# A four-layer pipelined kernel: stack rows dealt across SBUF, scratch doubled, the write of v moved to ScalarE's queue, and a new order of steps

**Profile.** One profiled execution on the slowest core, in us unless ns is written; L12 is line 12 of the kernel. 1 busy time (PEld: TensorE's weight loads), 2 busy tenths in 40 slices (PEclk: granted clock), 3 DMA queues, 4 the chain that ended last, 5 costly groups with the idle time before them and its releaser, 6 DMA issues.

```text
span 898.6 us, 14775 instructions
## 1 busy us (share of the span) xinstructions
PE 700.2 (78%) x5100; PEld 552.5 (61%) x5100; DVE 597.0 (66%) x1429; ACT 449.5 (50%) x897; POOL 410.0 (46%) x601
## 2 busy tenths in 40 slices
PE   3335657878989898989898889898979796967773
PEld 2324535466868676857686767576868584745462
DVE  4875456668888686868696878695869595626020
ACT  0103313547475656565657575656575656553630
POOL 3202020205564555554546565545555464434754
PEclk8558757889999899989999999898999998979866
DMA  5100666666667567574848485849393939390000
GB/s 180 59 0 13 66 76 67 75 68 75 69 86 77 79 68 86 67 88 53 101 53 103 52 103 59 96 48 108 36 118 37 106 36 107 37 106 3 12 12 12
DMA packets 298170, 60.57 MB, mean 67 GB/s; under 512 B 237352, under 2 KB 293616, under 8 KB 298096
## 3 DMA queue, kind: packets, MB, share of 16 engines
q1 hardware_dynamic: 298096, 59.63, 54.2%
HBM read 38.38 MB, written 20.97 MB: 66 GB/s over the span
## 4 chain that ended last, share of the span: by engine, by line
PE 30%; DMA 23%; DVE 19%; SPq 12%; issue 8%; POOL 4%; ACT 2%; POOLq 0%; DVEq 0%; ACTq 0%
DMA qk_scratch<-qk_part 13%; DMA kT<-qk_scratch 9%; SPq L418 7%; PE pA L590 7%; PE pB L606 6%; DVE nmax L1236 5%; SPq L446 4%; PE pC L707 4%; PE pO L658 3%; PE pS L632 2%; PE pA L529 2%; DVE spec L1080 2%; PE pC L729 1%; POOL hid_lo L1445 1%; PE pS L682 1%
## 5 line engine op out<-in xcount | busy, mean ns | idle before, releaser
L1236 DVE TENSOR_REDUCE nmax<-pB 128x2 f32<-128x512 f32 x256 | 167.9, 678 | 87.5 <-PE pB L606 86.5
L862 ACT ACTIVATE pt<-pS 128x512 f32<-128x512 f32 x256 | 149.1, 602 | 75.0 <-PE pS L632 74.0
L606 PE MATMUL pB<-kT,qT 96*128 96x256 bf16 x512 | 104.0, 306 | 51.5 <-DMA kT<-qk_scratch 48.0
L632 PE MATMUL pS<-qT,kT 98*128 98x256 bf16 x512 | 97.0, 294 | 25.7 <-DMA qT<-nmaxT 20.0
L1422 POOL TENSOR_TENSOR hsum<-hsum,hsq 128x512 f32<-128x512 f32 x48 | 63.5, 1322 | 95.8 <-ACT hsq L902 95.8
L606 PEld LDWEIGHTS pB<-kT,qT 96*128 96x128 bf16 x512 | 42.4, 107 | 87.3 <-DMA kT<-qk_scratch 52.5
L1417 POOL TENSOR_TENSOR hh<-hr 128x512 f32<-128x512 f32 x64 | 68.4, 1069 | 40.7 <-ACT hr L890 40.7
L707 PE MATMUL pC<-x3T,w1T 128*128 128x256 f32 x256 | 81.4, 343 | 5.0 <-ACT hr L890 2.7
L1445 POOL TENSOR_TENSOR hid_lo<-hh,hid 128x512 fp32r<-128x512 f32 x64 | 81.8, 1278 | 1.3
L632 PEld LDWEIGHTS pS<-qT,kT 98*128 98x128 bf16 x512 | 45.2, 105 | 58.9 <-DMA qT<-nmaxT 21.0
L707 PE MATMUL pC<-x3T_lo,w1T 128*128 128x256 f32 x256 | 74.0, 315 | 0.0
(11 more groups left out here) (175 smaller groups left out, 1754.4 us busy)
## 6 DMA issues: line engine op xcount, KB each, us to landing
qk_scratch<-qk_part SPq DMA_DIRECT2D x48, 256.0 KB, 6.5
qT<-qk_scratch SPq DMA_DIRECT2D x96, 128.0 KB, 4.5
kT<-qk_scratch SPq DMA_DIRECT2D x96, 128.0 KB, 5.4
xa<-in_x SPq DMA_DIRECT2D x16, 256.0 KB, 5.1
v_scratch<-qkv SPq DMA_DIRECT2D x16, 256.0 KB, 5.8
v_heads<-v_scratch SPq DMA_DIRECT2D x16, 256.0 KB, 5.8
out_y<-y SPq DMA_DIRECT2D x16, 256.0 KB, 5.4
pt<-in_wfc SPq DMA_DIRECT2D x1, 1024.0 KB, 7.3
```

What stands on the lines that cost most here:

```text
L606: ins = pe.matmul(pB[h % 2][:, s * T:(s + 1) * T], qT[k][0:STACK, u * P:(u + 1) * P], kT[k][0:STACK, h * T:(h + 1) * T], start=True, stop= ...
L632: ins = pe.matmul(pS[h % 2][:, s * T:(s + 1) * T], kT[k][:, u * P:(u + 1) * P], qT[k][:, h * T:(h + 1) * T], start=True, stop=True)
L862: act.activation(pt[:, (h // 4) % 2, h % 4].rearrange("p s n -> p (s n)"), pS[h % 2][:], ACT.Exp, scale=HD ** -0.5).then_inc(S["probs"], 1)
L1236: dve.tensor_reduce(nmax[:, h * SIDES:(h + 1) * SIDES], pB[h % 2][:].rearrange("p (s k) -> p s k", s=SIDES), AX.X, ALU.max, negate=True).t ...
```

**Starting point.**

| | us |
|---|---|
| median of three runs | 904.76 |
| the profiled execution | 901.82 |
| its span (first to last instruction) | 898.6 |
| PE busy | 700.2 (78%) |
| DVE busy | 597.0 (66%) |
| ACT busy | 449.5 (50%) |
| POOL busy | 410.0 (46%) |
| mean granted TensorE clock | 0.886 of full speed |

**Task.**

```
x = LN(x + attention by FFT: q = x Wq, kv = x Wkv, FFT over 16 channels of each head,
                             normalise, cumulative sum over tokens, product, inverse FFT, Wo)
x = LN(x + gated experts:    8 experts, gate from a normalised projection, argmax, low-rank update)
x = LN(x + softmax attention with 16 heads of 16 channels over 256 tokens)
x = LN(x + MLP 256 -> 1024 -> 256 with ternary weights, relu squared, RMS norm)
```

**Modification.** Four things change.

- **Rows dealt out.** The destination of a read-back is no longer 16 neighbouring partitions (`r*16 .. r*16+15`) but every sixth one (`r, r+6, .., r+90`). `qT` and `kT` are permuted alike, so the product is the same sum.
- **Scratch doubled.** `qk_scratch` has two halves, by the batch's parity. `g_out_0` waits for the reads of two batches back, and `g_first`, `g_mid` and `g_low` wait for the former *write* of their own part in place of its reads.
- **`g_v_out` moves from SP to ACT**, which issues it on its own queue.
- **A new order of steps** on all five engines.

The diff, with two lines of the old table and two of the new one:

```
 ORDER = (
...
-    "g_out_1:+1 w_load:+1 w_load_fc:+1 b_rows:+1 g_in_0:+1 g_out_2:+1 w_load_proj:+1 g_in_1:+1 g_in_2:+1 "
-    "p_load c_store:+1 g_v_in:+1 g_out_0 g_v_out "
...
+    "g_in_0:+1 g_out_2:+1 g_in_1:+1 w_load:+1 w_load_fc:+1 g_in_2:+1 c_store:+1 g_v_in:+1 g_out_0 p_load "
+    "b_rows w_load_proj:+1 g_out_1 "
...
-    scratch = nc.dram_tensor("qk_scratch", [3, 2 * T * D], BF16).ap()
+    scratch = nc.dram_tensor("qk_scratch", [2, 3, 2 * T * D], BF16).ap()
...
                 if n == 0:
                     sp.wait_ge(S["first_done"], nth(i, PER["first_done"], 1))
                     apart(sp)
-                    if has(i):
-                        sp.wait_ge(S["qk_in"], before(i, PER["qk_in"]))
+                    if has(i, 2):
+                        sp.wait_ge(S["qk_in"], before(i, PER["qk_in"], back=2))
...
-                sp.dma_start(scratch[n].rearrange("(u p n) -> p u n", p=P, n=2 * HD),
+                sp.dma_start(scratch[k, n].rearrange("(u p n) -> p u n", p=P, n=2 * HD),
...
-                            sp.dma_start(dst[r * HD:(r + 1) * HD, :].rearrange("d (h n) -> d h n", h=HEADS),
-                                         scratch[n].rearrange("(w h d n) -> w d h n", w=2, h=HEADS, d=HD)[w]
+                            sp.dma_start(dst[r:STACK:PARTS, :].rearrange("d (h n) -> d h n", h=HEADS),
+                                         scratch[k, n].rearrange("(w h d n) -> w d h n", w=2, h=HEADS, d=HD)[w]
                                          ).then_inc(S["qk_in"], 16)
-
-            def g_v_out(i, k):
-                sp.wait_ge(S["qkv_sb"], nth(i, PER["qkv_sb"], 3))
...
             def g_first(i, k):
                 act.wait_ge(S["qkv_sb"], nth(i, PER["qkv_sb"], 3))
                 if has(i):
-                    act.wait_ge(S["qk_in"], before(i, PER["qk_in"]))
+                    act.wait_ge(S["hi_out"], before(i, PER["hi_out"]))
...
             def g_mid(i, k):
                 act.wait_ge(S["rest_done"], nth(i, PER["rest_done"], 1))
                 if has(i):
-                    act.wait_ge(S["qk_in"], before(i, PER["qk_in"]))
+                    act.wait_ge(S["mid_out"], before(i, PER["mid_out"]))
...
+            def g_v_out(i, k):
+                act.wait_ge(S["qkv_sb"], nth(i, PER["qkv_sb"], 3))
+                apart(act)
+                if has(i):
+                    act.wait_ge(S["v_in"], before(i, PER["v_in"]))
+                apart(act)
+                act.dma_start(v_scratch.rearrange("(h p n) -> p h n", p=P, n=2 * HD),
+                             vals.rearrange("p (h n) -> p h n", n=2 * HD)).then_inc(S["v_out"], 16)
...
             def g_low(i, k):
                 dve.wait_ge(S["mid_done"], nth(i, PER["mid_done"], 1))
                 if has(i):
-                    dve.wait_ge(S["qk_in"], before(i, PER["qk_in"]))
+                    dve.wait_ge(S["low_out"], before(i, PER["low_out"]))
```

More of the change, by code:

```diff
@@ L98 @@
 ORDER = (
[4 rows of a table removed]
-    "e_outt_0 a_prt b_max_14 e_outt_1 b_max_15 a_attn w_turn_1:+1 e_ont c_ms e_wo a_xt:-1 b_maxt_t c_y "
[14 rows of a table removed]
-    "e_outt_norm_1 b_max_read_15 g_rest b_maxt_0 a_res1 c_ms_read b_maxt_1 a_bn g_low a_mean e_res "
-    "b_maxt_sb e_bn a_norm1 e_mean e_norm c_res c_bn a_xt_lo:-1 w_qkv_split_1 w_qkv_split_2 w_scale_0 "
[6 rows of a table removed]
[19 rows of a table added]
+    "c_ms_read b_maxt_0 b_maxt_1 g_rest a_res1 b_maxt_sb a_bn g_low e_res a_mean e_bn e_mean a_norm1 "
+    "e_norm c_res "
[4 rows of a table added]
 ).split()
@@ L452, in c_store @@
                 sp.dma_start(out[i].rearrange("(p s) d -> p s d", s=SIDES), y[:]).then_inc(S["y_out"], 16)
-            steps = dict(p_load=p_load, g_v_out=g_v_out, g_v_in=g_v_in, b_rows=b_rows, c_store=c_store,
+            steps = dict(p_load=p_load, g_v_in=g_v_in, b_rows=b_rows, c_store=c_store,
                          w_load=w_load, w_load_fc=w_load_fc, w_load_proj=w_load_proj)
@@ L910, in c_hi @@
                                ).then_inc(S["hi_done"], 1)
-            steps = dict(b_keep=b_keep, g_first=g_first, g_mid=g_mid, e_vt_sb=e_vt_sb, a_xt_sb=a_xt_sb, a_squares=a_squares, a_prt_sb=a_prt_sb, g_x1t_sb=g_x1t_sb,
+            steps = dict(b_keep=b_keep, g_v_out=g_v_out, g_first=g_first, g_mid=g_mid, e_vt_sb=e_vt_sb, a_xt_sb=a_xt_sb, a_squares=a_squares, a_prt_sb=a_prt_sb, g_x1t_sb=g_x1t_sb,
                          g_exp=g_exp, g_mixt_sb=g_mixt_sb, g_x2t_sb=g_x2t_sb, e_ont_sb=e_ont_sb,
```

**After the run.** Faster: a run takes 6.4% less time than it did.

The changed kernel takes 847.49 us (median of four runs, 844.8 to 849.56) against 905.25 us. The ratio is 0.9356, 95% interval 0.9323 to 0.9389: 6.4% less. The forecast was 853 us, in a range from 834 to 884, and "faster" with a chance of 0.90. The profiled execution took 846.78 us, its span is 844.0 us.

The account below looks back on a forecast made before the run. The prediction took the DRAM detour of Q and K, for which PE waits 4.19 us a turn, as the bound. Fifteen intervals at 3.15 us plus 4.3 once took 51.5 off the 898.6 us span, giving 853 us, range 834 to 884.

Parts of the forecast that it names:

- The waits: On PE, once a turn each: 2.86 us for kT and 1.33 for the rows of maxima, 4.19 together, would both go.
- The read-backs: The twelve DRAM reads of a turn: dealt rows cut each from 1.19 to 0.60 us, landing no sooner than 4.2 us.
- The turn: One batch's interval in the middle of the run: 42.6 us, 3.15 less than before.
- The floor: On PE: without its two waits a turn would be 41.55 us, where PE itself is the limit.
- The hand-overs: Banks passed between DVE and PE during the maxima, c_ms included: 1.0 us a turn added, between 0 and 4.19.
- Write of v: Moved from SP to ACT: SP's 2.13 us hold goes, ACT's issue costs 0.4 us (bounds 0.37 and 2.13).
- SP's new order: On SP: nmaxT 1.8 us earlier, load of x costing 0.4, part 1 1.8 later, kT 4.3 to 5.6 earlier.
- Start and drain: Before the first and after the last interval: 0, except 4.3 us off once for the bare first DRAM detour.
- The sum: Whole run: 15 x 3.15 = 47.2 us plus 4.3 once, 51.5 off the span, so 853 us.
- Slow read-backs: Rival on the DRAM reads: they get no faster, only SP's order acts, 882 us; chance 0.12.
- New waits of the order: Rival on PE, DVE and ACT: bank hand-overs take 2.2 us a turn back, 871 us; chance 0.12.
- The ms read: Rival on PE and DVE: c_ms and the ms read hang on POOL's sums and hold the turn, 932 us; chance 0.06.

Follow-up runs that it names:

- the old order: The changed kernel with the old order of steps, all else of the change kept: 823.14 us, ratio 0.9120 to the kernel before.
- the split in 3: Turns of the changed kernel (847.49 us) and of the old order (823.14 us), each split at DVE's first and last read of the maxima.
- contiguous again: The changed kernel with the read-backs' rows on neighbouring partitions again: 898.84 us, ratio 0.9953 to the kernel before.

**Why the prediction was right, and where it was not.**

**The waits.** Right: kT's wait and the maxima's, 4.19 us a turn, are both gone. kT's last read is issued at 542.89 and lands 2.6 us later, at 545.5; `b_max_0` of that turn starts at 547.8. That is 2.3 us to spare, and 1.5 to 2.7 were forecast.

**The read-backs.** The mechanism was right, the size too small. Landings fell to 2.8 us in the median, where I kept the 4.2 us of the earlier trace rows as a floor: that minimum was one of reads queued behind slow reads, not a latency. The trace of before had it: the first read into qT of the turn in the earlier trace rows, issued at 557.16 with no read ahead of it, landed after 3.3 us with contiguous rows. Part 2's write lands after 4.8 us in the turn shown above, not 9.4; about 6 was forecast. And dealt reads leave SP 0.65 us apart, not 0.49. I had taken 0.60 us as the read's own time; it is the issue that now sets the pace.

**The turn.** 42.6 forecast, 42.7 measured, and this is the step that was right for the wrong reasons. It stood on two terms. The floor, "41.55 us, which is where PE itself is the limit", was a turn of the old order with its dips of the clock left in; with the waits gone the clock is 1.00, and the old order runs at 40.5. The turn of 44.50 us at clock 1.00 in the earlier trace rows, less the 4.19, would have given 40.3. The hand-overs, 1.0 us for the new order, were too small: it costs 2.2 us a turn. The errors, 1.1 and 1.2 us with opposite signs, cancel; that 42.6 came out is luck. The one hand-over that I had put a number to, c_ms, is not among the waits: POOL's last sum ends at 519.6 us and PE does c_ms at 523.1. I had named the place (DVE is nearly always busy during the maxima) and not the rule that the split in 3 suggests: work of PE moved from the stretch with the maxima, where PE has time to spare, into the one that PE sets makes the turn longer.

**Write of v.** The issue on ACT took 0.37 us, at the lower bound. I gave it no gain of its own beyond SP's hold; measured alone it brings 2.0%.

**SP's new order.** "1.8 us earlier" for nmaxT: measured against the write of part 0, its copy ends at 527.18 - 525.15 = 2.0 us, before at 554.44 - 549.13 = 5.3, so 3.3 us earlier. The load of x, put at 0.4 us, holds SP for 2.3, so the rows go out 3.0 us after part 0 and not at once behind the copy; before it was 5.5. Part 1 was forecast 1.8 us later than before: it is issued 4.9 us after part 0, before 3.0, so 1.9 later, as forecast.

**Scratch doubled.** Right, nothing, as far as the kernel before shows it; on the faster kernels it was not tried alone, but 0.9120 against 0.9115 for the parts without it leaves it little.

**Start and drain.** Taken as 0, with 4.3 us for the first detour. Measured +4.0 and -9.6. In the start batch 0's gate now waits behind `a_sums`: PE does its mix product at 83.1 us, not 80.4, and `g_x2t` at 89.1, not 85.6. The old order has batch 0's part 0 at 99.7 us, so the start is the new order's. In the drain the old order takes 116.9 us, the change 110.9 and the kernel before 120.5: 6.0 of the 9.6 us come with the new order, but only once the rows are dealt (contiguous again: 117.2). What shortens it I have not taken apart.

**The sum.** 51.5 us of span were forecast, 47.2 of them in the intervals; 54.6 and 49.0 were measured. A middle turn gave 3.0 us and not 3.15, and the short last interval made up for it, which the sum did not foresee. The prediction also gives two ranges, 836 to 868 for the forecast alone and 834 to 884 with the rivals, and calls both 836 and 834 its best case; its own sum gives 836.

**The rivals.** Slow read-backs: refuted. New waits of the order: this one was true in part, hidden in the forecast's own sum; the 2.2 us a turn that it gave them is what the new order costs. The ms read: POOL's last sum ends 3.5 us before c_ms, and PE has no wait of its own there. The forecast's total is right, but the change is a gain of 8.8% (dealt rows and v) of which the new order gives 2.6% back.

**What to carry to other kernels.**

Time each part of a bundle by itself before crediting the bundle: here one line of addressing made as much as the whole change or a little more, and a reordering that removes a visible wait made the kernel slower. When small DMAs land slowly, look at which partitions their rows touch before shortening queues. A schedule has stretches that different engines set; fill the idle engine where it idles, and do not move its work to where it is the limit.

**What the runs showed of the hardware.**

- A DMA of 16 neighbouring partitions in 512-byte runs moves 110 to 130 GB/s; the same bytes to every sixth partition 201, which is also what SP feeds by starting one read of 128 KB every 0.65 us.
- An issue of a read to strided partitions holds SP longer, 0.61 against 0.45 us, in every kernel with spread rows.
- Two DVE instructions stretched when POOL ran long ones beside them: the norm's two instructions took 0.73, 0.87 and 2.35 us, `spec`'s two 2.14, 2.37 and 3.25, by what POOL did beside them, and POOL's subtraction took 1.75 us instead of 1.28. Moving one POOL step moved the loss from one DVE instruction to the next.
- The clock went with the waits: in the kernel before, whose middle turns wait up to 3.7 us for kT, the granted clock of a turn was 0.93 to 1.00 (1.00 in two of ten); in the change and with the old order it was 1.00 in every stretch of 40 us from 300 to 700 us.
